# A recommendation network in one launch: row groups for the bottom layer, small index loads, and a reordered first pass

**Trace summary.** The page is one execution under the profiler, slowest core; times in us unless marked ns, Lnnn a source line. Parts: engine busy times, 40 slices in busy tenths (PEclk is TensorE's granted clock), DMA queues, the critical chain, the costliest instruction groups (busy, mean ns, idle before and its releaser), DMA issues.

```text
span 179.7 us, 4331 instructions
## 1 busy us (share of the span) xinstructions
PE 164.6 (92%) x1807; PEld 128.2 (71%) x1807; DVE 86.7 (48%) x179; ACT 53.0 (29%) x79; POOL 101.7 (57%) x111
## 2 busy tenths in 40 slices
PE   6899997997898849999999999999999999999982
PEld 5745434776776628877888787878887887988982
DVE  2614139899867983134561414456140445602322
ACT  0043094708435802122132122223212222201114
POOL 2777777777777777777777777777773000000000
PEclk9999999999999999999999999999999999999999
DMA  1899999756999922222252332225322000000000
GB/s 36 229 255 228 213 374 392 269 178 157 346 347 250 308 63 57 54 58 55 51 167 53 58 54 48 57 48 139 86 49 44 0 0 0 0 0 0 0 4 0
DMA packets 9879, 21.25 MB, mean 118 GB/s; under 512 B 2943, under 2 KB 4486, under 8 KB 9868
## 3 DMA queue, kind: packets, MB, share of 16 engines
q1 hardware_dynamic: 6146, 13.31, 22.7%
q0 software_dynamic: 3488, 7.30, 18.0%
q10 hardware_dynamic: 234, 0.48, 1.0%
HBM read 19.51 MB, written 1.57 MB: 117 GB/s over the span
## 4 chain that ended last, share of the span: by engine, by line
PE 83%; DVE 10%; ACT 3%; issue 2%; POOL 0%; DVEq 0%; POOLq 0%; ACTq 0%
PE sum_ps L709 24%; PE gram_ps L709 13%; PE gram_ps L694 8%; PE turn_ps L738 5%; PE feat_ps L682 5%; PE sum_ps L905 5%; DVE w_lo L480 4%; PE sum_ps L719 4%; PE sum_ps L725 3%; PE sum_ps L720 3%; PE sum_ps L895 2%; PE gram_ps L895 2%; PE feat_ps L859 2%; PE turn_ps L859 1%; ACT pair_hi L398 1%
## 5 line engine op out<-in xcount | busy, mean ns | idle before, releaser
L279 POOL DMA_INDIRECT gathered<-in_L_rec_emb_tables,rows x104 | 99.8, 960 | 31.9 <-issue 30.8
L709 PE MATMUL sum_ps<-w_hi,h_hi 128*128 128x512 f32 (+1 forms) x72 | 29.5, 410 | 0.0
L403 ACT ACTIVATE h_hi<-turn_ps 128x512 fp32r<-128x512 f32 (+1 forms) x21 | 12.1, 577 | 54.9 <-PE turn_ps L738 54.9
L709 PE MATMUL sum_ps<-w_hi,h_lo 128*128 128x512 f32 (+1 forms) x72 | 27.5, 382 | 0.0
L709 PE MATMUL sum_ps<-w_lo,h_hi 128*128 128x512 f32 (+1 forms) x72 | 27.4, 381 | 0.0
L480 DVE TENSOR_TENSOR w_lo<-w_raw,w_hi 128x256 fp32r<-128x256 f32 (+1 forms) x68 | 23.6, 419 | 5.3 <-ACT w_hi L368 5.3
L487 DVE COPY feat<-feat_ps 128x256 f32<-128x256 f32 (+2 forms) x16 | 8.4, 528 | 25.2 <-PE feat_ps L682 25.0
L519 DVE SCALAR_TENSOR_TENSOR h_lo<-turn_ps,h_hi 128x512 fp32r<-128x512 f32 (+1 forms) x21 | 14.0, 665 | 13.4 <-ACT h_hi L403 13.4
L682 PE MATMUL feat_ps<-ident,gathered 128*128 128x128 f32 x104 | 15.9, 274 | 4.8 <-DVE feat L487 2.7
L682 PEld LDWEIGHTS feat_ps<-ident,gathered 128*128 128x128 f32 x104 | 12.5, 141 | 8.8 <-issue 5.3
L368 ACT ACTIVATE w_hi<-w_raw 128x1024 fp32r<-128x1024 f32 (+1 forms) x17 | 16.9, 1049 | 6.3 <-DMA w_raw<-in_L_rec_tw 6.3
(11 more groups left out here) (90 smaller groups left out, 196.9 us busy)
## 6 DMA issues: line engine op xcount, KB each, us to landing
w_raw<-in_L_rec_tw SPq DMA_DIRECT2D x4, 1024.0 KB, 8.4
w_raw<-in_L_rec_tw SPq DMA_DIRECT2D x6, 512.0 KB, 5.8
gathered<-in_L_rec_emb_tables,rows POOLq DMA_INDIRECT x104, 3.7
xpart<-xpart_dram SPq DMA_DIRECT2D x3, 512.0 KB, 3.6
b<-in_L_rec_tb SPq DMA_DIRECT2D x2, 512.0 KB, 10.7
xpart_dram<-share_stage SPq DMA_DIRECT2D x2, 512.0 KB, 9.4
bw1s<-in_L_rec_bw SPq DMA_DIRECT2D x1, 512.0 KB
xpart_dram<-sums SPq DMA_DIRECT2D x1, 512.0 KB
```

Of the source, the lines that this page charges most:

```text
L279: pool.indirect_dma_start(out=gat[:, k, :], out_offset=None, in_=all_rows, in_offset=bass.IndirectOffsetOnAxis(ap=rows[:, col:col + 1], ax ...
L403: act.activation(dst, turn_ps[half][:, 0:width].rearrange("p (k b) -> p k b", b=P), ACT.Relu).then_inc(turn_hi[half], 1)
L709: m = pe.matmul(dst, h[part == 2][:, k, :], w[part == 1][:, k, cols], start=step == 0, stop=step == 3 * count - 1)
```

**Old kernel.**

| | us |
|---|---|
| time, median of 3 runs (lowest to highest) | 182.27 (180.71 to 185.2) |
| profiled execution's own time | 181.49 |
| its span | 179.7 |
| TensorE (PE) busy, share of the span | 164.6, 92% |
| VectorE (DVE) busy | 86.7, 48% |
| ScalarE (ACT) busy | 53.0, 29% |
| GpSimd (POOL) busy | 101.7, 57% |

**Reference program.**

```python
# B=512 samples, 26 tables of 12500 rows x 128, dense 512x13
x = dense
for w, b in bot_params:                  # 13 -> 512 -> 256 -> 128
    x = relu(x @ w + b)
feats = vmap(lambda tbl, idx: tbl[idx])(emb_tables, indices)
T = concatenate([x[None], feats], axis=0).transpose(1, 0, 2)   # 512 x 27 x 128
Z = einsum('bie,bje->bij', T, T)         # one 27x27 Gram matrix a sample
R = Z[:, TRIU_I, TRIU_J]                 # its 351 upper pairs
x = concatenate([x, R], axis=1)          # 479
for i, (w, b) in enumerate(top_params):  # 479 -> 1024 -> 1024 -> 512 -> 256 -> 1
    y = x @ w + b
    x = sigmoid(y) if i == 4 else relu(y)
```

**Patch.** The dense input is copied four times beside itself with 32 columns each before it is transposed, and the four 128-column parts of the bottom layer's weights are loaded at partitions 0, 32, 64 and 96, so each of the four products uses row groups of its own. The indices of the first four gathers come by two small DMAs, already transposed, and are clamped apart from the rest. The cuts of the first top layer's weights move behind the shares on both engines. The Gram's half on ScalarE is copied ahead of three cuts, the pairs are copied by ScalarE and VectorE in two parts, the share of chunk 3 is stored first, later weight loads wait for gathers of chunk 1, and in the pass the feature groups 3 to 7, and the turn of the first layer's second half, stand later. The spacers of the prologue are 16, 16 and 8 where there were 10.

```diff
--- before.py
+++ after.py
@@ -113,7 +113,7 @@
         zs, zs_at = new("gram", [P, NF, ZB])
         both, _ = new("gram_by_sample", [P, WRAP, ZB])
         xpart, xpart_at = new("xpart", [P, n1])
-        sums, _ = new("sums", [P, n1])
+        sums, sums_at = new("sums", [P, n1])
         sums3, sums3_at = new("sums3", [P, n3])
         b1, _ = new("b1", [P, n2])
         b2, _ = new("b2", [P, n3])
@@ -130,6 +130,11 @@
         prob, _ = new("prob", [P, CHUNKS])
         assert place[0] <= nc.sbuf_usable_end, place[0] - nc.sbuf_usable_end
 
+        idx_t = at("idx_t", [P, GROUPS[0]], I32, sums_at)
+        idx_w = at("idx_w", [P, GROUPS[0]], F32, sums_at + 32)
+        idx_r = at("idx_r", [P, GROUPS[0]], F32, sums_at + 64)
+        base_t = at("base_t", [P, GROUPS[0]], F32, sums_at + 96)
+
         w0h = at("w0_hi", [P, n1], F32R, h1_at)
         w0l = at("w0_lo", [P, n1], F32R, h1l_at)
         w0raw = at("w0_raw", [P, n1], F32, h1l_at)
@@ -155,11 +160,12 @@
 
         bot0 = new_early("bot0", [P, U0 // P, B])
         bot1 = new_early("bot1", [P, U1 // P, B])
-        bw0s = new_early("bw0s", [n_dense, U0])
+        bw0s = new_early("bw0s", [P, P])
         bw1s = new_early("bw1s", [P, U0 // P, U1])
         bw2s = new_early("bw2s", [P, U1 // P, emb])
         den = new_early("den", [P, CHUNKS * n_dense])
-        denT = new_early("denT", [n_dense, B])
+        den4 = new_early("den4", [P, CHUNKS, 4, 32])
+        denT = new_early("denT", [P, B])
         brow = new_early("brow", [7, P])
         bcol = new_early("bcol", [P, 7])
 
@@ -193,6 +199,9 @@
         ident_step, ident_ready = sem("ident_step"), sem("ident_ready")
         chain = sem("vector_chain")
         late_rows = sem("late_rows_ready")
+        idx_t_in, base_set, first_rows = sem("idx_t_in"), sem("base_set"), sem("first_rows_ready")
+        first_chain = sem("first_chain")
+        den_zero, den_spread = sem("den_zeroed"), sem("den_spread")
         early_turned, bcol_ready = sem("early_turned"), sem("bcol_ready")
         bot_full = sem("bot_full")
         bot_act, bot_dve = sem("bot_read_scalar"), sem("bot_read_vector")
@@ -228,6 +237,11 @@
         def row_of(i, j):
             return P + i * NF - i * (i + 1) // 2 + j - i - 1
 
+        def skewed(first, end):
+
+            corner = both[:, 1 + first:2 + first, first:first + 1]
+            return bass.AP(corner.tensor, corner.offset, [list(corner.ap[0]), [ZB + 1, end - first], [ZB, ND]])
+
         def load_w1(queue, t):
 
             for i in range(NJ * t, NJ * (t + 1)):
@@ -240,6 +254,16 @@
                 queue.dma_start(w1raw[at_p:at_p + (ND - 1) * (n - 1) + 1:ND - 1, t, :],
                                 tw0[row_of(a, a + ND + 1):row_of(a, a + ND + 1) + n, :]).then_inc(w1_in[t], DMA)
 
+        def load_first(queue, odd):
+
+            queue.dma_start(idx_t[odd * SUB:(odd + 1) * SUB, :],
+                            indices[odd:2 * GROUPS[0]:2, 0:B:2 * CHUNKS].rearrange("k s -> s k"),
+                            allow_slow_non_contiguous=True).then_inc(idx_t_in, DMA)
+
+        def load_bw0(queue, n):
+
+            queue.dma_start(bw0s[32 * n:32 * n + n_dense, :], bw0[:, n * P:(n + 1) * P]).then_inc(bw0_in, DMA)
+
         w1_loads = [NJ, 2 * NJ - 1 - ND + NJ, 1]
         piece = [(w0h[:, :], w0l[:, :], w0raw[:, :], w0_in)]
         first = [(w1h[:, t, :], w1l[:, t, :], w1raw[:, t, :], w1_in[t]) for t in range(3)]
@@ -264,13 +288,15 @@
                 out=w1raw[:, 2, :], out_offset=None, in_=tw0,
                 in_offset=bass.IndirectOffsetOnAxis(ap=prow[:, 0:1], axis=0),
             ).then_inc(w1_in[2], DMA)
-            pool.wait_ge(turn_lo[0], 1)
+            pool.wait_ge(first_rows, 1)
             all_rows = tables.rearrange("t v e -> (t v) e")
 
             for c in range(CHUNKS):
                 if c == 1:
                     pool.wait_ge(late_rows, 1)
                 for g, size in enumerate(GROUPS):
+                    if c == 0 and g == 1:
+                        pool.wait_ge(turn_lo[0], 1)
                     if c > 0:
 
                         pool.wait_ge(turned, NG * (c - 1) + g + 1)
@@ -284,11 +310,12 @@
 
         @block.sync
         def _(sp):
+            sp.dma_start(prow[:, :], pair_row).then_inc(prow_in, DMA)
+            load_first(sp, 1)
             sp.dma_start(idx_i[:, :], indices).then_inc(idx_in, DMA)
             sp.dma_start(ends[:, :], table_ends).then_inc(idx_in, DMA)
-            sp.dma_start(prow[:, :], pair_row).then_inc(prow_in, DMA)
-            sp.dma_start(den[:, :], dense.rearrange("(p c) k -> p (c k)", c=CHUNKS)).then_inc(den_in, DMA)
-            sp.dma_start(bw0s[:, :], bw0).then_inc(bw0_in, DMA)
+            load_bw0(sp, 0)
+            load_bw0(sp, 1)
             sp.dma_start(brow[0:4, :], bb0.rearrange("(m p) -> m p", p=P)).then_inc(bias_in, DMA)
             sp.dma_start(brow[4:6, :], bb1.rearrange("(m p) -> m p", p=P)).then_inc(bias_in, DMA)
             sp.dma_start(brow[6:7, :], bb2.rearrange("(m p) -> m p", p=P)).then_inc(bias_in, DMA)
@@ -299,9 +326,9 @@
             w2_rows = tw1.rearrange("(k p) n -> p k n", p=P)
             w3_rows = tw2.rearrange("(k p) n -> p k n", p=P)
 
-            def behind(g):
-
-                sp.wait_ge(loaded[g], DMA * GROUPS[g])
+            def behind(g, c=0):
+
+                sp.wait_ge(loaded[g], DMA * GROUPS[g] * (c + 1))
 
             def load_w2(i):
                 sp.dma_start(w2raw[:, 2 * i:2 * i + 2, :], w2_rows[:, 2 * i:2 * i + 2, :]).then_inc(w2_in[i], DMA)
@@ -332,16 +359,20 @@
             sp.wait_ge(bot_full, 7)
             sp.wait_ge(x_hi, 1)
             sp.wait_ge(x_raw, 1)
+            store_share(3, stage3)
             load_w3(0)
             load_w3(1)
+            behind(0, 1)
+
+            sp.wait_ge(xp_stored[2], DMA)
+            load_w3(2)
+            load_w3(3)
+            behind(1, 1)
+            sp.dma_start(w4raw[:, :, :], tw3.rearrange("(k p) n -> p k n", p=P)).then_inc(w4_in, DMA)
             sp.dma_start(b1[:, :], tb1.partition_broadcast(P)).then_inc(b1_in, DMA)
+            behind(2, 1)
             store_share(2, stage2)
-            store_share(3, stage3)
-            load_w3(2)
-
-            sp.wait_ge(xp_stored[2], DMA)
-            load_w3(3)
-            sp.dma_start(w4raw[:, :, :], tw3.rearrange("(k p) n -> p k n", p=P)).then_inc(w4_in, DMA)
+            behind(3, 1)
             sp.dma_start(b2[:, :], tb2.partition_broadcast(P)).then_inc(tail_in, DMA)
             sp.dma_start(b3[:, :], tb3.partition_broadcast(P)).then_inc(tail_in, DMA)
             sp.dma_start(w5[:, :], tw4.rearrange("n o -> (n o)").partition_broadcast(P)).then_inc(tail_in, DMA)
@@ -390,10 +421,8 @@
                                ACT.Copy).then_inc(gram_act, 1)
 
             def pairs(c):
-                act.wait_ge(blocks_turned, 2 * c + 2)
-                blocks = both[:, 1:2, 0:1]
-                skewed = bass.AP(blocks.tensor, blocks.offset, [list(blocks.ap[0]), [ZB + 1, NF], [ZB, ND]])
-                act.activation(prs[:, :, :], skewed, ACT.Copy).then_inc(pairs_read, 1)
+                act.wait_ge(blocks_turned, 2 * c + 1)
+                act.activation(prs[:, 0:JA, :], skewed(0, JA), ACT.Copy).then_inc(pairs_read, 1)
                 act.wait_ge(pairs_turned, c + 1)
                 act.activation(rh[:, :, :], gram_ps[1][0:PK, 0:3 * P].rearrange("p (t b) -> p t b", t=3),
                                ACT.Copy).then_inc(pair_hi, 1)
@@ -407,6 +436,10 @@
                 act.wait_ge(bot_full, n + 1)
                 act.activation(dst, early_ps[n % 4][:, :], ACT.Relu, bias=bcol[:, n:n + 1]).then_inc(bot_act, 1)
 
+            load_first(act, 0)
+            act.dma_start(den[:, :], dense.rearrange("(p c) k -> p (c k)", c=CHUNKS)).then_inc(den_in, DMA)
+            load_bw0(act, 2)
+            load_bw0(act, 3)
             act.wait_ge(idx_in, 2 * DMA)
             load_w1(act, 1)
             act.wait_ge(early_turned, 4)
@@ -415,23 +448,23 @@
             bottom_relu(0, bot0[:, 0, :])
             bottom_relu(2, bot0[:, 2, :])
             cut(W0)
-            cut(W1)
             bottom_relu(4, bot1[:, 0, :])
-            cut(W1 + 1)
-            cut(W1 + 2)
-            cut(W2)
 
             act.wait_ge(bot_full, 7)
             act.activation(xh[:, :], early_ps[2][:, :], ACT.Relu, bias=bcol[:, 6:7]).then_inc(x_hi, 1)
             features(0, 0)
             act.wait_ge(x_raw, 1)
             act.activation(feat[:, :, 0], xT[:, 0:P], ACT.Copy).then_inc(feat_x, 1)
+            cut(W1)
             features(0, 2)
+            cut(W1 + 1)
+            cut(W1 + 2)
+            cut(W2)
+            gram_out(0)
+            features(0, 4)
             cut(W2 + 1)
             cut(W2 + 2)
             cut(W2 + 3)
-            gram_out(0)
-            features(0, 4)
             features(0, 6)
             cut(W2 + 4)
             cut(W2 + 5)
@@ -453,8 +486,8 @@
                 relu_hi(h2h[:, 0:4, :], 0, 2 * c + 2)
                 features(c + 1, 4)
```

(105 more changed lines are left out.)

**After the run.** The edit cost 3.0% of the run time.

The changed kernel takes 186.99 us (median of 4 executions, 185.44 to 187.66), the kernel before 182.12 us in the same comparison: a ratio of 1.0295 (95% interval 1.0246 to 1.0345). It is slower.

What follows compares the result with a forecast made beforehand. The prediction took a serial chain through the bottom network as the bound up to 31 us, then VectorE to 66 us. Terms 2.1 + 1 + 0.4 + 0.7, taken as about 4.3 us, gave 177.9 us, between 174.3 and 181.6.

Steps and rivals of the forecast that it cites:

- The sum's terms: Whole kernel: gains of 2.1 us from order, 1 us from filled VectorE gaps, 0.4 us from pair copy, 0.7 us from turn.
- The deferred turn gives 0.7 us in the last pass: Last pass: placing the turn of the first layer's second half later was to save 0.7 us.
- the later order 2.1 us in the first: First pass: with the feature group and its copy later, TensorE was to have done three more 0.7 us row steps, 2.1 us.
- the 1 us of cuts to be put into VectorE's gaps: First pass, 50 to 58 us: VectorE's gaps of 2.6 us were to be filled with about 1 us of cuts.
- Four row groups turn 7.0 us into about 2, and 3 to 4 us reach the end of the bottom network: Bottom network: overlapping first-layer products were to take about 2 us for 7.0, its end coming 3 to 4 us sooner.
- VectorE is full behind it, and little of that arrives: After the bottom network: 4.2 us of moved weight cuts go ahead of the Gram's copy, so not all the gain arrives.
- The halved pair copy gives 0.4 us: Pair copy: halving it was to save 0.4 us, once.
- The passes in between keep their length: Passes between first and last: full of TensorE's work, they were to keep their length.
- The way to the other side that I named: Bottom network's second layer wholly at the slow rate, 13.7 us, and moved cuts delaying the Gram's copy: 183.5 us.

**Why the prediction was wrong.**

I predicted 177.9 us, faster by 4.3; measured were 186.99 us for 182.12 before, slower by 4.9. The sum's terms, 2.1, 1, 0.4 and 0.7 us (4.2 in all, and not the 4.3 I took), were about work that moves between engines. The step that failed first is one that isn't in it: I counted the 30 short spacers added to the prologue as nothing, and they set off the main cause.

**The main cause of the slowdown: TensorE runs out of code in the first pass, and its clock falls to half.** The 30 spacers are 60 more TensorE records ahead of the first pass. In the profiled execution TensorE stands still for 1.80 us at the last of the 128 product records of a Gram burst, with a 16 KB instruction packet on the way. From 1.6 us behind the stop the clock is at 1.2 GHz for 3.4 us, which loses 1.7 us. These 3.5 us are as much as the first pass lost net (38.76 for 35.21 us), and nearly all of the 3.8 us between the two profiled spans. Sixty records of tiny transposes put into the old prologue, and nothing else, made the old kernel slower by 2.3% (1.2% to 3.3%; the four executions took 182.64 to 187.87 us), with a stop of about 1.4 us after the same 1729th record. In both traces TensorE goes on 2.39 us after a 16 KB instruction packet starts. Five wide products in place of the 40 short spacers took the stop out of the changed kernel and brought it from a ratio of 1.0295 (1.0246 to 1.0345) to 1.0177 (1.0090 to 1.0264), 2.6 us less. That is less than 3.5 us, as the clock then fell behind another wait. So the stop is shown to come and go with the 60 records; how much of the loss the slow stretch behind it makes over all executions is not. The Trainium skill ("Runtime: NRT & Kernel Launch", section "Instruction fetch mechanics") says that an engine's code memory is refilled in blocks of 16 KiB, 256 instructions, while the engine goes on, and that the cost of this is mostly hidden. The trace agrees on the block, 16 KB a packet; the cost is not hidden at the burst, while no other packet of the changed kernel has such a stop behind it.

**"The deferred turn gives 0.7 us in the last pass, and the later order 2.1 us in the first": wrong in sign for the turn.** The row steps put ahead of it let VectorE's second half of h_lo start at 58.55 for 57.30 us, and the 24 cuts behind it end 1.3 us later (67.3 us), though I had them end at 65 to 66. In the last pass the turn costs 0.6 us (29.91 for 29.32 us). With the turn put back, on the kernel with the five wide products, the time fell from 184.41 to 182.93 us and the ratio from 1.018 (1.009 to 1.026) to 1.005 (1.000 to 1.010). The later feature group did what I said, TensorE had three more row steps done when it had to wait, but its wait ended 1.8 us later (68.46 for 66.66 us), and the net at 76 us was 0.6 us and not 2.1. That is also all that came of the 1 us of cuts to be put into VectorE's gaps: 14 cuts stood ahead of the block of 24 where there were 12, and the block still ended later.

**Waits added up and not looked at one by one.** I took TensorE's wait for VectorE as time that could be filled. The change filled none of it: TensorE's last two waits in this stretch were 0.86 and 2.65 us and are 0.40 and 3.20 us, as much in sum and more in one piece. A second long wait came up ahead of the Gram, 2.15 us where 0.61 had been. Behind such waits the granted clock fell to half in the changed kernel's variants: behind 3.16 us with the five wide products (6.8 us at half rate), behind 2.10 and 2.39 us with the early turn as well (3.4 us each). The old order isn't free of it: with the 30 tiny transposes the old kernel's clock fell behind a wait of 2.14 us. In the old kernel's own profile it did not fall behind 2.65 us, and in the changed kernel's not behind 3.20 us. It differs from execution to execution: with the five wide products and the early turn the one execution with a mean clock of 1.000 took 180.60 us, seven with 0.980 or 0.981 took 182.50 to 183.17 us. Half of the 24 cuts left out takes the wait for VectorE away, and both kernels then took the same, 179.24 us (that variant) and 179.23 us (the old one), but with intervals of 0.9% to either side; the ratio of 1.005 that was left of the loss is too small to be placed by them.

**"Four row groups turn 7.0 us into about 2, and 3 to 4 us reach the end of the bottom network": right in the number, in part by luck.** The four products took 2.1 us. But I had the second layer start about 4 us sooner, with 1 us of new waiting; the products started 2.2 us later than before, and the layer 2.9 us sooner. The other 1 us of the 3.84 us by which the high part of the network's output started sooner came from TensorE's fast rate, which began at 16.0 us for 20.8, and on this I had not counted.

**"VectorE is full behind it, and little of that arrives": right, but not for the moved cuts alone.** The Gram's copy started at 46.00 for 45.91 us. VectorE was not as full as I had read it, 30.7 of the 35 us from 31 to 66 us before the change, but it had no time to spare ahead of that copy: 15.28 of the 16 us from 28 to 44 us after it. With six of the twelve moved cuts back in the gap it still came no sooner, as VectorE then waited 1.81 us for TensorE in the fillers between the feature groups. So the fillers, which I had counted as free, hold the stretch as well.

**"The halved pair copy gives 0.4 us": right.** From the start of VectorE's copy of the first Gram to the reading of its pairs it took 3.44 us for 3.82. "The passes in between keep their length" holds too: 32.10 and 31.04 us for 31.79 and 31.39.

**The way to the other side that I named,** a second layer of the bottom network wholly at the slow rate, did not happen. The time ended on that side by another way.

What stays open: how much each of the two limits of the first 46 us (VectorE's cuts, TensorE's fillers) would give, how often a wait of a given length costs the slow stretch, and what makes up the 1.5 us between the changed kernel's profiled execution and its median.

**What to carry to other kernels.**

An instruction that fills time is also code: where a burst of many short instructions comes later, count the records ahead of it, and look in the trace for an "issue" gap next to an instruction DMA before blaming the order of the work. Fill time with few long instructions, as the five wide products did here. When work is reordered around a wait, follow the longest single wait and what the granted clock does behind it, and ask which engine's next step the moved instruction feeds.

**What the runs showed of the hardware.**

- TensorE stopped for 1.80 us in a burst of 128 product records of 27 columns (about 14 ns each), with a 16 KB instruction packet that started 1.0 us after the burst began; it went on 2.39 us after the packet's start, and so it did behind the stop of 1.4 us in the old kernel with 60 more records. The same code 60 records shifted ran through.
- The stop hit the first pass alone. In the later passes of the loop there is no instruction packet and no gap, with the same burst.
- TensorE's clock fell to half for 3.4 or 6.8 us behind waits of 1.80, 2.10, 2.14, 2.25, 2.39 and 3.16 us in some executions, and behind waits of 2.65 us (before) and 3.20 us (after) it did not in others.
- With the same prologue up to there, the fast rate began at 16.0, 17.7 or 19.8 us in different executions, and the bottom network's output at 25.6 to 28.0 us: up to 2.4 us by chance.
